# GNN with routed experts: all three groups' one-hots, transposes and destination look-ups ahead of the three aggregations in the second attention

### What does this kernel compute?

```python
# x (6250, 256); src, dst (100000,), sorted by dst
x = x + gnn0(layernorm(x))                 # first attention
x = x + experts0(layernorm(x))             # 6 experts, 2 for each node
# second attention, the part that the change touches
h = (layernorm(x) @ W).reshape(n, 4, 64)
a_src, a_dst = einsum(h, att_src), einsum(h, att_dst)        # (n, 4)
e = leaky_relu(a_src[src] + a_dst[dst], 0.2)                 # edges and self loops
ex = exp(e - m[dst])                                         # m: a maximum, it cancels out
out = segment_sum(ex * h[src], dst) / segment_sum(ex, dst)
x = x + relu(out + bias)
x = x + experts1(layernorm(x))             # 8 experts, 2 for each node
```

### Which lines change?

On VectorE the one-hots of group 2 move from behind the weighing of group 0 (and behind a tile's finish) to before the scores of group 0. On ScalarE the copies of group 2's turned one-hots move from between the exponentials of groups 0 and 1 to before those of group 0. On TensorE all turns come first, then all look-ups, and the three aggregations follow one another. GpSimd's and SyncE's programs stay, and no buffer is added.

```diff
--- before.py
+++ after.py
@@ -1735,13 +1735,12 @@
                     V.tensor_tensor(rows, rows, ex, ALU.mult).then_inc(msg_ready, 1)
 
                 def first_group(ch, s):
-                    one_hots(s, 0)
-                    one_hots(s, 1)
+                    for j in J:
+                        one_hots(s, j)
                     scores(ch, s, 0)
                     weigh(s, 0)
 
                 def other_groups(ch, s):
-                    one_hots(s, 2)
                     scores(ch, s, 1)
                     weigh(s, 1)
                     scores(ch, s, 2)
@@ -1869,11 +1868,10 @@
                 total = act.snap(s0 + n)
                 with act.Fori(0, total) as s:
                     ahead = act.snap(s + 1)
-                    keep_turned(s, 0)
-                    keep_turned(s, 1)
+                    for j in J:
+                        keep_turned(s, j)
                     exps(s, 0)
                     keep_sources(ahead, 0)
-                    keep_turned(s, 2)
                     exps(s, 1)
                     keep_sources(ahead, 1)
                     exps(s, 2)
@@ -1916,16 +1914,13 @@
                     pe.sem_inc(passed, 1)
                     with pe.Fori(0, n) as g:
                         s = pe.snap(s0 + g)
-                        turn(s, 0)
-                        turn(s, 1)
-                        destinations(s, 0)
-                        destinations(s, 1)
+                        for j in J:
+                            turn(s, j)
+                        for j in J:
+                            destinations(s, j)
                         freed(pe, acc_done, s)
-                        aggregate(s, 0)
-                        turn(s, 2)
-                        destinations(s, 2)
-                        aggregate(s, 1)
-                        aggregate(s, 2)
+                        for j in J:
+                            aggregate(s, j)
 
 
 # ---- launch: one core; inputs and outputs as the reference has them ----
```

### Where does the old version spend its time?

How to read it: one execution, slowest core, us unless ns; L and a number is a source line. 1 busy time by engine, 2 the same in 40 slices (tenths; PEclk the granted TensorE clock), 3 DMA queues, 4 the chain that set the end, 5 groups by cost and what they waited for, 6 DMA issues and landing times. The chain is left out here.

```text
span 2777.6 us, 56679 instructions
## 1 busy us (share of the span) xinstructions
PE 2068.1 (74%) x13133; PEld 1850.5 (67%) x13134; DVE 1568.3 (56%) x4212; ACT 1003.3 (36%) x2846; POOL 1496.1 (54%) x1455
## 2 busy tenths in 40 slices
PE   5323228989376878887887878877707999999997
PEld 4223218978355666666666666666707999999997
DVE  5566525655574666666666656665624554555544
ACT  3233316766241111111111111111505666566664
POOL 2357753434106777777777777775572332334323
PEclk9755559999786887978878788887558999999999
DMA  7312243333354444444444444443652233333331
GB/s 183 88 47 79 77 117 105 113 85 108 120 180 112 113 112 111 111 111 114 112 110 113 110 112 112 110 110 90 190 155 73 45 95 49 71 69 69 70 50 22
DMA packets 203711, 279.33 MB, mean 101 GB/s; under 512 B 74307, under 2 KB 157870, under 8 KB 203430
## 3 DMA queue, kind: packets, MB, share of 16 engines
q0 software_dynamic: 82160, 200.19, 27.1%
q1 hardware_dynamic: 120736, 77.86, 10.7%
q10 hardware_dynamic: 776, 0.89, 0.1%
HBM read 202.11 MB, written 78.46 MB: 101 GB/s over the span
## 5 line engine op out<-in xcount | busy, mean ns | idle before, releaser
L1701 POOL DMA_INDIRECT at_G<-h_as,at_idx x850 | 815.8, 960 | 388.5 <-issue 260.0
L1905 PE MATMUL at_pAgg<-at_G,at_OH 128*128 128x260 f32 x1700 | 553.7, 495 | 135.8 <-DVE at_ACC L1753 96.4
L1905 PEld LDWEIGHTS at_pAgg<-at_G,at_OH 128*128 128x128 f32 x1700 | 415.6, 251 | 238.3 <-DVE at_G L1735 151.6
L1226 POOL DMA_INDIRECT out_dram<-e_ob,e_to x108 | 171.2, 1585 | 400.2 <-DMA out_dram<-e_ob,e_to 192.4
L1845 ACT ACTIVATE at_OT<-at_pTr 128x384 f32<-128x384 f32 (+1 forms) x300 | 125.7, 470 | 672.5 <-PE at_pTr L1890 672.2
L1418 ACT ACTIVATE e_full<-e_pH,g_bias_hidden 128x256 f32<-128x256 f32 x640 | 327.3, 511 | 108.8 <-PE e_pH L1323 92.0
L1499 DVE TENSOR_TENSOR e_hT_low<-e_full,e_hT_high 128x256 fp32r<-128x256 f32 x536 | 258.8, 496 | 109.1 <-ACT e_hT_high L1419 108.3
L1321 PE MATMUL e_pH<-e_xT_high,e_WA_high 128*128 128x256 f32 x1072 | 308.0, 287 | 6.5 <-DVE e_WA_low L1494 3.9
L1322 PE MATMUL e_pH<-e_xT_low,e_WA_high 128*128 128x256 f32 x1072 | 303.0, 283 | 0.0
L1323 PE MATMUL e_pH<-e_xT_high,e_WA_low 128*128 128x256 f32 x1072 | 302.8, 282 | 0.0
L1735 DVE TENSOR_TENSOR at_G<-at_G,at_pIds 128x1536 f32<-128x1536 f32 x150 | 249.8, 1665 | 91.5 <-ACT at_pIds L1852 91.5
(11 more groups left out here) (319 smaller groups left out, 3880.4 us busy)
## 6 DMA issues: line engine op xcount, KB each, us to landing
e_xs<-slot_rows_e SPq DMA_DIRECT2D x55, 261.0 KB
e_xs<-slot_rows_e SPq DMA_DIRECT2D x54, 257.0 KB
at_G<-h_as,at_idx POOLq DMA_INDIRECT x850
b_rows<-expert_out SPq DMA_DIRECT2D x14, 896.0 KB, 6.9
g_raw_first<-in_L_ffn_W_dram POOLq DMA_DIRECT2D x8, 1024.0 KB, 8.3
g_raw_last<-in_L_ffn_W_dram POOLq DMA_DIRECT2D x8, 1024.0 KB, 6.5
xt_ar<-a_og SPq DMA_DIRECT2D x7, 910.0 KB, 4.4
h_as<-b_og SPq DMA_DIRECT2D x7, 910.0 KB
```

The source lines that it names most:

```text
L1226: gp.indirect_dma_start(K.out, at, ob[b][:, s, :], None, bounds_check=NODES - 1, oob_is_err=False, compute_op=ALU.add).then_inc(sent[s], 16)
L1701: gp.indirect_dma_start(G[j][:, c, :], None, K.T1, bass.IndirectOffsetOnAxis(ap=idx[j][:, c:c + 1], axis=0)).then_inc(gathered[j], 16)
L1905: last = nc.tensor.matmul(pAgg[:, 0:DIM + 4], OH[j][:, c, :], G[j][:, c, :], start=(j == 0 and c == 0), stop=(j == NJ - 1 and c == CHUNKS[ ...
```

### How long did it take before?

| | before |
|---|---|
| median of 3 runs | 2777.71 us |
| the profiled execution's own time | 2779.21 us |
| its span in the profile | 2777.6 us |
| mean granted TensorE clock | 0.832 |
| TensorE matmul busy | 2068.1 us, 74% |
| VectorE busy | 1568.3 us, 56% |
| GpSimd busy | 1496.1 us, 54% |
| ScalarE busy | 1003.3 us, 36% |

### Did it help?

Change in run time: +0.26%.

The changed kernel takes 2782.07 us (median of 26 runs), the kernel before 2774.25 us (27 runs, its first three among them). The ratio is 1.0026, with a 95% interval of 1.0016 to 1.0036: slower by 7 us. The prediction had been 2772 us, from 2777.71.

A forecast was written before the change was run, and what follows sets the result against it. The TensorE and VectorE loop bounds, just above GpSimd's 21.4 us. It gets about 0.5 us shorter; at most 0.2 us is kept, 5 to 10 us over 50 steps, against 5 us of jitter: 2772 us, range 2757 to 2793.

The forecast's parts named there:

- nearly equal bounds: In the stage: GpSimd's 17 gathers need about 21.4 us a step, the loop of TensorE and VectorE nearly the same.
- sets the pace: In the stage: GpSimd waits some 0.15 to 0.2 us a step for the TensorE and VectorE loop, which binds.
- The third turn: On TensorE ahead of group 0's look-up: 0.71 us and a wait for the copies, about 1.1 us added.
- The time taken out between the weighings of groups 0 and 1: On VectorE: 0.82 us, the 0.30 before it and about 0.6 of a 0.99 us wait go, 1.5 to 1.7 us.
- the loop gets about 0.5 us shorter: TensorE and VectorE loop, each step: 1.5 to 1.7 us go and 1.1 come.
- GpSimd's 21.4 us then binds: On GpSimd, after the loop shortens: its gathers limit the step, so at most 0.2 us a step is kept.
- Some jitter returns as waits, and I count 5 us: On GpSimd: gathers start about 1.1 us later against the loop, so waits return, costing 5 us.
- A gain of 5 to 10 us: Over 50 steps of the stage: what the at most 0.2 us kept a step comes to.
- within 0.3%: Whole kernel: time within 0.3% of before, chance 0.43; faster by more had 0.33, slower by more 0.24.
- a hold-up of group 0's next gather: On GpSimd: group 0's later aggregation delays its next gather every step, 0.4 us a step, 20 us, or 2798 us.

### Why was the prediction wrong?

The prediction forecast a gain, 2772 us from 2777.71; the kernel became 7 us slower (1.0026, 1.0016 to 1.0036).

The main cause: the change puts the turns of group 2 ahead of group 0's look-up, so group 0 is scored 1.03 us later in a step (4.34 for 3.31 us behind the first turn). GpSimd, whose 17 gathers fill 21.42 us of a step of about 21.6 us, may gather group 0 anew only when its aggregation has ended, and now waits for that more often. The spare time there is how much sooner the aggregation lets GpSimd go (0.81 us behind its end) than GpSimd is free to start. Where it falls below nothing, GpSimd waits. Its median was 1.26 us before and is 0.50 us after the change; it is 1.98 us with the look-up put back first and 0.66 us with that kernel delayed. GpSimd's waits and stretched gathers grew from 8.4 to 19.6 us, and its gathers took 10.9 us longer from first to last in the profiled executions. With group 0's look-up put back ahead of the third turn it took 2763.53 us, 0.9972 of before. With a 0.9 us delay of group 0's scores on VectorE added to that kernel, and TensorE's order left alone, it was at 2782.68 us, 1.0044. With only the early one-hots of the change it took 2768.46 us, 0.9991 (0.9975 to 1.0007), no measurable difference.

Point by point:

- That GpSimd and the loop of TensorE and VectorE are nearly equal bounds was right. That the loop "sets the pace" was read from a single idle time of 0.66 us, of which 0.30 is usual, and was wrong: over all 50 steps of the kernel before GpSimd waited 12 times, 5.0 us in all, and only 3 times ahead of group 0. With 14 of the 17 gathers in a step, the old order's mean step was 20.6 us, so the loop was by itself already shorter than GpSimd's 21.42, and shortening it had little to give.
- The sizes of the parts were close. The third turn was put at 1.1 us ahead of group 0 and measured 1.03. The time taken out between the weighings of groups 0 and 1 was put at 1.5 to 1.7 us and measured 1.45.
- The step that failed is their sum: "the loop gets about 0.5 us shorter", so that "GpSimd's 21.4 us then binds". The two terms stand at different places and do not cancel. The 1.03 us stands ahead of an aggregation that GpSimd waits for. The 1.45 us stands behind it, ahead of the rows of group 2, which had not landed yet: VectorE's waits for landing gathers went from 18.7 to 53.0 us. From the last gather of one step through its landing (2.8 us from issue), the weighing and aggregation of group 2 and the next step's group 0 to the release of GpSimd, the way got 1.1 us longer (from 21.60 to 22.72 us in the mean, 1.04 of it the third turn), not 0.5 us shorter. The sum had left out that way.
- The shorter loop did not pay even where gathers don't limit it. With only 14 of the 17 gathers in each step, the changed order took 2739.49 us and the old one 2723.58, at a mean granted clock of 0.81 and 0.83 from 860 to 1860 us. The median step was 0.2 us shorter, but 18 of 49 steps took over 21 us, for 4. The prediction held the clock fixed. How much of the loss of the full kernel is due to it is open. It isn't needed for the main cause: the delayed kernel was slower still at a clock of 0.82.
- "Some jitter returns as waits, and I count 5 us" named the mechanism that decided, mis-sized: waits and stretched gathers rose by 11.2 us. Most waits stand right behind single steps of 22.8 to 24 us (10 of them, 6 before), beside a median of 21.6. Before the change such a step (23.1 us, three times between 1200 and 1550 us) cost 0.3 us ahead of group 0 and up to 0.8 ahead of group 1; after it, 0.4 to 1.0 us ahead of group 0. Long steps alone do not cost: the kernel with the look-up first has 8 of 22.5 to 22.8 us and waits once, 0.2 us.
- The working and the forecast do not agree. A gain of 5 to 10 us and a loss of 5 give 2773 to 2778 us, and not 2772.
- The measured 2782 us lies inside the range of 2757 to 2793 us, and 1.0026 in "within 0.3%", which had the largest chance, 0.43. The interval leaves out 1, so the sign was wrong, and that the time fell into the range is luck as far as the sum goes.
- The way in which it was to end slower, a hold-up of group 0's next gather, was the right one. It was priced at 0.4 us in every step, 20 us; it came in 16 of 50 steps, and the loss was 7 us.

### What carries over to other kernels?

- When one engine is full to within 1%, judge a reordering by what it does to that engine's releases, each by itself: here a delay ahead of a release was paid, and time saved behind it was not. Adding both into one loop length hides this.
- Work that fills a wait elsewhere should go behind the first result that the full engine needs. Here the third turn fits beside group 0's scores; the same parts in that order made the kernel 0.3% faster instead of 0.3% slower.
- Count all waits of the limiting engine over the stage before believing in the one of the step that you look at.

### What did the runs show of the hardware?

A gather on GpSimd took 0.95 us, but up to 1.21 us when it began at certain moments of VectorE's finish of a tile. In the changed kernel:

```profile
1424.96 0.96 POOL L1701 DMA_INDIRECT at_G<-h_as,at_idx  x1 [0.30 <-issue]
1425.13 0.42 DVE L1752 TENSOR_TENSOR at_ACC<-at_ACC,at_pAgg 128x260 f32<-128x260 f32 x1
...
1426.22 1.18 POOL L1701 DMA_INDIRECT at_G<-h_as,at_idx  x1 [0.30 <-issue]
...
1427.71 0.95 POOL L1701 DMA_INDIRECT at_G<-h_as,at_idx  x1 [0.30 <-issue]
```

The second row is VectorE's add of pAgg to ACC. From 1100 to 1900 us in four traces (the kernel before, the changed one, the changed one with group 0's look-up ahead of the third turn, and the changed one with the third look-up behind the first aggregation) all 79 gathers above 1.05 us began 1.05 to 1.52 us or 1.95 to 2.06 us behind that add, and gathers that began between 1.63 and 1.93 us behind it were never stretched. The later a gather began in such a stretch of time the less it took, so that 28 of the 39 in the changed kernel ended at the same moment, 3.15 us behind the add. So a shift of one engine against another by a few tenths of a microsecond decides whether this is paid: 16 gathers before, 39 in the changed kernel, 5 with group 0's look-up first, 45 with a delay of 0.9 us a step added to that. Which of VectorE's operations does it in the finish was not tried. But in the delayed kernel five stretched gathers stood outside the finish. They began 0.13 to 0.20 us behind the start of the delay's two additions of 256 columns, and all five ended 1.25 us behind that start:

```profile
1592.57 0.88 DVE L1726 TENSOR_TENSOR at_res<-at_bias 128x256 f32<-128x256 f32 x2 [2.14 <-PE at_pAd L1900]
1592.70 1.12 POOL L1701 DMA_INDIRECT at_G<-h_as,at_idx  x1 [0.30 <-issue]
```

So such additions alone can do it. The Trainium skill, "SBUF — State Buffer", section "SBUF: two separate sides", says that GpSimd cannot write the descriptors of its DMAs while VectorE runs certain operations that take both ports of a shared pair. The rows agree in that VectorE's work holds a gather up; no run here shows a port, or which operations take both.

From issue to landing a gather of 128 rows of 1040 bytes took 2.7 to 3.2 us, with a median of 2.8 (in the changed kernel, for the 250 gathers of group 2, whose landing its trace holds). The Trainium skill, "DMA: Bandwidth & Descriptors", section "Anatomy of one DMA — SWDGE (gpsimd) path", fits 2.0 us plus the bytes over 436e3 for such a DMA; for 133 KB that is an estimate of 2.3 us, and the trace is 0.5 us above it.

The granted clock of a stretch moved with the order of the same work: 0.82 before and 0.79 after the change from 860 to 1900 us, and 0.82 again with group 0's look-up first. The records of the clock in these traces hold only 0.5 and 1.0 (1.2 and 2.4 GHz), so a mean of 0.82 is 36% of the time at the lower level, and 0.79 is 42%. With 14 gathers a step, the same 22 matmuls of the last two aggregations took 5.09 us in a step of the old order, at a granted clock of 1.00, and 8.13 us in one of the changed order, at 0.62, where TensorE had idled 2.69 us ahead of them.
